# Layer 1: swapped weights for the rotation, two head layouts, selected-key scores turned, values of four heads in one pass

### Which function is being tuned?

```python
def _rope(x, cos, sin):
    x1, x2 = jnp.split(x, 2, axis=-1)
    return jnp.concatenate([x1 * c - x2 * s, x1 * s + x2 * c], axis=-1)
...
q = jnp.concatenate([q_nope, q_rope], axis=-1)          # q_rope = _rope(nq @ w_dq_rope)
k1 = jnp.concatenate([k_nope, k_rope], axis=-1)         # latent keys, k_rope shared by all heads
_, idx = jax.lax.top_k((x @ w_imp)[..., 0], 32)
sel = jnp.take_along_axis(x, jnp.sort(idx)[:, :, None], axis=1)
ks, vs = sel @ w_selk, sel @ w_selv                     # 32 selected keys, ks is rotated
kw, vw = x @ w_wink, x @ w_winv                         # kw is rotated
a1 = _attn(q, k1, v1, causal=True)
a2 = _attn(q, ks, vs, causal=False)
a3 = _attn(q, kw, vw, causal=True)
out = (g[:, 0] * a1 + g[:, 1] * a2 + g[:, 2] * a3) @ w_proj
```

### What does the change do?

The rotated halves are no longer swapped by VectorE across partitions: the projection is computed a second time for the 64 rotated dimensions with weights whose halves are exchanged (`wdqr`, `winkr`), into bank 7, one head in partitions 0 to 63 and the other in 64 to 127. For that, even heads keep their rotated dimensions in partitions 0 to 63 and odd heads in 64 to 127, with zeros in the 32 that are left over; the latent keys are stored in both layouts. VectorE makes one product with the cosines and one with the sines for a piece, and GpSimd adds head by head. The scores of the selected keys are computed with the keys as weights, four heads side by side in the partitions, copied by ScalarE and turned by two transposes. The units of a group are in another order, with the selected keys last. The values of the last 128 queries are multiplied for all four heads after the second of the two units; the turned probabilities have four buffers instead of two. The outputs of all groups lie in the two halves of bank 0. The diff, cut:

```diff
...
+    out["cos2"] = np.concatenate([np.concatenate([c.T, c.T, one]), np.concatenate([one, c.T, c.T])], 1).astype(np.float32)
+    out["sinT"] = np.concatenate([s.T, -s.T, s.T, -s.T]).astype(np.float32)
+    out["sinR"] = np.concatenate([-s.T, s.T, -s.T, s.T]).astype(np.float32)
...
-                pT = lsb("probT1", [P, 2, 512])
+                PR = 4
+                pT = lsb("probT1", [P, PR, 512])
+                s2T = lsb("s2T", [P, S])
...
-                GU = [(0, 0, 0), (1, 0, 0), (0, 1, 0), (1, 1, 0), (2, 0, 0), (0, 1, 2), (1, 1, 2)]
+                GU = [(0, 0, 0), (1, 0, 0), (0, 1, 0), (0, 1, 2), (1, 1, 0), (1, 1, 2), (2, 0, 0)]
+                VALUED_WITH = [0, 1, 2, 2, 3, 3, 4]
+                NV = max(VALUED_WITH) + 1
+                A_TURNED_KEYS = 5
...
                 def out_ps(g):
-                    return bank[7 * (g % 2)][:, 0:S]
+                    return bank[0][:, g % 2 * S:(g % 2 + 1) * S]
+
+                def beside_ps(g):
+                    return SPARE[:, 0:S]
...
+                def valued(u):
+
+                    g, n = divmod(u, NG)
+                    return g * NV + VALUED_WITH[n] + 1
...
                     kind, h = PIECES[i]
                     ps = bank[1][:].rearrange("p (h s) -> p h s", h=2)
-                    tmp, dst, n = (tk, k3T, QK) if kind[0] == "k" else (tq, qT, P)
-                    ins = dve.tensor_tensor(dst[:, g % 2, h:h + 2, :], ps[0:n], bc(cosT[0:n], 2), ALU.mult)
-                    for a in range(2):
-
-                        ins = dve.tensor_tensor(tmp[half(1 - a), h:h + 2, :], ps[half(a)], bc(sinT[half(a)], 2), ALU.mult)
-                    ins.then_inc(sem("turned"), 1)
-
-                def project(pe, g, i):
+                    tmp, dst = (tk, k3T) if kind == "k" else (tq, qT)
+                    dve.tensor_tensor(dst[:, g % 2, h:h + 2, :], ps, cos2, ALU.mult).then_inc(sem("scaled"), 1)
+                    dve.tensor_tensor(tmp[:, i % 2, :], bank[7][:, 0:S], sinR[:], ALU.mult).then_inc(sem("turned"), 1)
+
+                def project(pe, g, i, p):
 
                     kind, h = PIECES[i]
                     h += g % G1 * HG
+                    wt, wr, src = (wink, winkr, xnT[:]) if kind == "k" else (wdq, wdqr, ccT[0:QL, :])
+                    if p:
+                        pe.wait_ge(sem("scaled"), p)
                     for n in range(2):
-                        o = bank[1][:, n * S:(n + 1) * S]
-                        if kind == "k":
-                            mm = pe.matmul(o[0:QK, :], wink[:, (h + n) * QK:(h + n + 1) * QK], xnT[:], start=True, stop=True)
-                        else:
-                            mm = pe.matmul(o, wdq[:, (h + n) * P:(h + n + 1) * P], ccT[0:QL, :], start=True, stop=True)
+                        pe.matmul(bank[1][:, n * S:(n + 1) * S], wt[:, (h + n) * P:(h + n + 1) * P], src, start=True, stop=True)
+                    if p:
+                        pe.wait_ge(sem("turned"), p)
+                    for n in range(2):
+                        mm = pe.matmul(bank[7][n * ROPE:(n + 1) * ROPE, 0:S], wr[:, (h + n) * ROPE:(h + n + 1) * ROPE], src, start=True, stop=True)
                     mm.then_inc(sem("piece_ps"), 1)
 
                 def add_turned(pool, g, i, done):
 
                     kind, h = PIECES[i]
                     tmp, dst = (tk, k3T) if kind == "k" else (tq, qT)
-                    to = dst[0:ROPE, g % 2, h:h + 2]
-                    pool.tensor_tensor(to, to, tmp[:, h:h + 2], ALU.add).then_inc(sem(kind + "_added"), 1)
+                    for a in range(2):
+                        r = slice(a * ROPE, (a + 1) * ROPE)
+                        to = dst[r, g % 2, h + a]
+                        ins = pool.tensor_tensor(to, to, tmp[r, i % 2], ALU.add)
+                        if a == 0:
+                            ins.then_inc(sem(kind + "_even"), 1)
+                            pool.wait_ge(sem(kind + "_even"), done)
+                    ins.then_inc(sem(kind + "_added"), 1)
                     pool.wait_ge(sem(kind + "_added"), done)
...
                     def copy_probT(u):
                         n = 512 if UNITS[u][1] < 2 else 2 * P
                         act.wait_ge(sem("probT_ps"), u + 1)
-                        if u >= 2:
-                            act.wait_ge(sem("pv"), u - 1)
-                        act.activation(pT[:, u % 2, 0:n], bank[5 + u % 2][:, 0:n], ACT.Copy).then_inc(sem("probT"), 1)
+                        if u >= PR:
+                            act.wait_ge(sem("pv"), valued(u - PR))
+                        act.activation(pT[:, u % PR, 0:n], bank[5 + u % 2][:, 0:n], ACT.Copy).then_inc(sem("probT"), 1)
...
                     for i in range(LAST):
+                        if i in EVACUATE_AT:
+                            evacuate(EVACUATE_AT[i])
...
                         if 3 <= i < NU + 3:
                             copy_probT(i - 3)
+                        if i < NU and i % NG == A_TURNED_KEYS:
+                            act.wait_ge(sem("s2_ps"), i // NG + 1)
+                            act.activation(s2T[:], beside_ps(i // NG), ACT.Copy).then_inc(sem("s2T"), 1)
...
                         if k == 2:
-                            if g == 0:
-                                pe.wait_ge(sem("k2T"), 1)
-                            for n in range(T * HG):
-                                tt, h = divmod(n, HG)
-                                mm = pe.matmul(ps[:, n * KEEP:(n + 1) * KEEP], qT[0:QK, s, h, tt * P:(tt + 1) * P], k2T[:, g * HG + h, :], start=True, stop=True)
+                            pe.wait_ge(sem("s2T"), g + 1)
+                            for tt in range(T):
+                                mm = pe.transpose(ps[:, tt * P:(tt + 1) * P], s2T[:, tt * P:(tt + 1) * P], ident[:])
...
-                                    mm = pe.matmul(ps[:, o:o + kn], qT[:, s, n, t * P:(t + 1) * P], k1T[:, 0:kn], start=False, stop=True, skip_group_check=True)
+                                    mm = pe.matmul(ps[:, o:o + kn], qT[:, s, n, t * P:(t + 1) * P], k1T[:, n % 2, 0:kn], start=False, stop=True, skip_group_check=True)
                                 else:
-                                    mm = pe.matmul(ps[:, o:o + kn], qT[0:QK, s, n, t * P:(t + 1) * P], k3T[:, s, n, 0:kn], start=False, stop=True, skip_group_check=True)
+                                    mm = pe.matmul(ps[:, o:o + kn], qT[:, s, n, t * P:(t + 1) * P], k3T[:, s, n, 0:kn], start=False, stop=True, skip_group_check=True)
                         mm.then_inc(sem("scores"), 1)
+
+                    def selected(g):
+
+                        if g == 0:
+                            pe.wait_ge(sem("k2T"), 1)
+                            pe.wait_ge(sem("extra"), len(EXTRA))
+                        if g == 2:
+                            pe.wait_ge(sem("uk"), 1)
+                        if g == 3:
+                            pe.wait_ge(sem("latT"), 1)
+                        for h in range(HG):
+                            mm = pe.matmul(beside_ps(g)[h * KEEP:(h + 1) * KEEP, :], k2T[:, g * HG + h, :], qT[:, g % 2, h, :], start=True, stop=True)
+                        mm.then_inc(sem("s2_ps"), 1)
...
                     def values(u):
                         g, k, t, h = UNITS[u]
+                        if t and h == 0:
+                            return
                         pe.wait_ge(sem("probT"), u + 1)
-                        if g >= 2 and u % NG == 0:
-
-                            pe.wait_ge(sem("otT"), g - 1)
+                        if g and u % NG == 0:
+
+                            pe.wait_ge(sem("otT"), g)
                         if u == 0:
                             pe.wait_ge(sem("values"), len(VALUES))
-                        if u == 4:
-                            pe.wait_ge(sem("extra"), len(EXTRA))
                         o, last = out_ps(g), u % NG == NG - 1
                         if k == 2:
-                            mm = pe.matmul(o, v2[:, g].rearrange("p h v -> p (h v)"), pT[:, u % 2, 0:S], start=False, stop=False, skip_group_check=True)
+                            mm = pe.matmul(o, v2[:, g].rearrange("p h v -> p (h v)"), pT[:, u % PR, 0:S], start=False, stop=last, skip_group_check=True)
                         elif t == 0:
                             for n in range(HG):
-                                mm = pe.matmul(o[n * VH:(n + 1) * VH, 0:P], vv[:, k, 0, g * HG + n, :], pT[:, u % 2, n * P:(n + 1) * P],
+                                mm = pe.matmul(o[n * VH:(n + 1) * VH, 0:P], vv[:, k, 0, g * HG + n, :], pT[:, u % PR, n * P:(n + 1) * P],
                                                start=u % NG == 0, stop=False, skip_group_check=True)
                         else:
                             for j in range(T):
-                                for n in range(2):
-                                    hh, b = h + n, n * T + j
```

(78 more changed lines are left out.)

91 lines of the change are left out of this document (39 added, 52 removed).

### Where does the old version spend its time?

One profiled execution on the slowest core, in us unless ns is written; L12 is line 12 of the kernel. 1 busy time (PEld: TensorE's weight loads), 2 busy tenths in 40 slices (PEclk: granted clock), 3 DMA queues, 4 the chain that ended last, 5 costly groups with the idle time before them and its releaser, 6 DMA issues. The chain is left out here.

```text
span 2082.2 us, 35325 instructions
## 1 busy us (share of the span) xinstructions
PE 1811.7 (87%) x12150; PEld 1445.3 (69%) x12150; DVE 1400.8 (67%) x3406; ACT 809.0 (39%) x2405; POOL 709.0 (34%) x919
## 2 busy tenths in 40 slices
PE   5766989898989898989688779898989899989997
PEld 4544767676767676767454458787878787878787
DVE  4545868686767776777566656676767676767676
ACT  1322646463646463646223223333333323333332
POOL 0013545453545453545322323222222222222222
PEclk9867999998999998999898879999999999999999
DMA  5000000000000000000210000000000000000000
GB/s 145 0 0 1 1 0 0 0 0 0 0 0 0 0 0 0 0 0 0 90 60 0 0 1 1 1 0 0 0 0 0 0 0 0 0 0 0 0 0 20
DMA packets 13500, 16.69 MB, mean 8 GB/s; under 512 B 5256, under 2 KB 11408, under 8 KB 13088
## 3 DMA queue, kind: packets, MB, share of 16 engines
q1 hardware_dynamic: 12512, 16.01, 2.4%
q10 hardware_dynamic: 960, 0.33, 0.1%
HBM read 15.29 MB, written 1.05 MB: 8 GB/s over the span
## 5 line engine op out<-in xcount | busy, mean ns | idle before, releaser
L1103 POOL TENSOR_TENSOR kk<-kk,edge 128x128 f32<-128x128 f32 x448 | 213.3, 477 | 630.3 <-PE bank L1209 621.8
L1050 DVE COPY_PREDICATED pT<-level,bank 128x256 f32<-128x256 uint32 x448 | 232.1, 518 | 158.6 <-PE bank L1209 154.2
L1736 ACT ACTIVATE sc<-bank,nmax 128x256 f32<-128x256 f32 (+1 forms) x512 | 209.6, 419 | 290.3 <-DVE nmax L1616 290.3
L1209 PE MATMUL bank<-qp,kk 128*128 128x128 f32 x1792 | 277.6, 283 | 23.3 <-DVE qp L1055 23.3
L1209 PEld LDWEIGHTS bank<-qp,kk 128*128 128x128 f32 x1792 | 244.0, 192 | 66.1 <-DVE qp L1055 46.5
L1534 POOL TENSOR_TENSOR sc<-sc,rr 128x512 f32<-128x512 f32 (+1 forms) x224 | 219.8, 983 | 165.4 <-DVE rr L1527 159.0
L1136 ACT ACTIVATE hm<-bank,b 128x256 f32<-128x256 f32 x256 | 121.1, 473 | 336.4 <-PE bank L1177 335.7
L1055 DVE TENSOR_TENSOR qp<-qp,edge 128x256 f32<-128x256 f32 x448 | 192.4, 429 | 0.0
L1616 DVE TENSOR_REDUCE nmax<-bank 128x2 f32<-128x512 f32 (+1 forms) x192 | 132.7, 691 | 45.5 <-PE bank L1819 39.5
L1177 PE MATMUL bank<-xnT,w 128*128 128x256 f32 x512 | 154.0, 383 | 0.0
L1401 POOL TENSOR_TENSOR k3T<-k3T,tk 64x512 f32<-64x512 f32 x66 | 83.1, 1259 | 182.3 <-DVE tk L1381 182.3
(11 more groups left out here) (340 smaller groups left out, 3719.3 us busy)
## 6 DMA issues: line engine op xcount, KB each, us to landing
w<-in_W SPq DMA_DIRECT2D x2, 2048.0 KB
wqkvg<-in_W_qkvg SPq DMA_DIRECT2D x1, 2048.0 KB
out_x<-x SPq DMA_DIRECT2D x1, 1024.0 KB, 5.1
level<-in_c_level SPq DMA_DIRECT2D x1, 896.0 KB
selk<-in_w_selk SPq DMA_DIRECT2D x1, 768.0 KB, 4.8
wink<-in_w_wink SPq DMA_DIRECT2D x1, 768.0 KB, 6.4
wdq<-in_w_dq SPq DMA_DIRECT2D x1, 576.0 KB, 5.4
up<-in_up2T SPq DMA_DIRECT2D x1, 512.0 KB, 4.0
```

Source lines behind the costliest of these rows:

```text
L1050: dve.copy_predicated(right, level[:, n - 1, :].rearrange("p (c h) -> p c h", h=h), ps[:, 0:S].rearrange("p (c h) -> p c h", h=h))
L1103: pool.tensor_tensor(k, k, two[:, :, 1:2].broadcast_to([P, S // (2 * h), h]), ALU.mult).then_inc(sem("keyed"), 1)
L1209: mm = pe.matmul(ps[:, t * P:(t + 1) * P], kk[:, s, t * P:(t + 1) * P], q, start=True, stop=True)
L1736: ins = act.activation(sc[:, i % RS, h * kn:(h + 1) * kn], ps[:, h * kn:(h + 1) * kn], ACT.Exp, bias=nmax[:, i % RS, h:h + 1], accum_out=r ...
```

### What were the times without the change?

| | |
|---|---|
| time, median of 3 runs | 2083.4 us (2079.33 to 2092.19) |
| time of the profiled execution | 2084.03 us |
| its span | 2082.2 us |
| TensorE busy, whole span | 1811.7 us (87%) |
| VectorE, ScalarE, GpSimd busy | 1400.8, 809.0, 709.0 us |
| mean granted clock | 0.938 |
| exponentials of layer 1 (first and last start) | 184.6 to 1009.7 us |
| stretch 80 to 990 us: TensorE, VectorE, ScalarE, GpSimd busy | 792.73, 646.01, 444.14, 410.06 us |

### Faster or slower?

New time over old: 1.0101, so slower.

The changed kernel takes 2106.42 us, median of 14 runs (2092.76 to 2111.13), against 2084.28 us for the kernel before (14 runs, 2078.11 to 2092.19). The ratio is 1.0101, with a 95% interval of 1.0085 to 1.0117: slower by 1%. The profiled execution took 2104.84 us, its span is 2103.0 us.

A forecast was written before the change was run, and what follows sets the result against it. TensorE was taken to bound the kernel. Per iteration, +0.6 us of its work, -3 for earlier queries, +1 for a new wait and -1 for a shorter last unit gave near -2.4, -20 us over eight: 2064 us, range 2036 to 2104.

The forecast's parts named there:

- queries that come sooner: Layer 1, second query projection's wait for VectorE (0.37 us) and the adds behind it: 3 us saved per iteration.
- the lighter last unit: End of a group in layer 1: a shorter last unit gives about 1 us per iteration.
- TensorE's work was to stay level: Layer 1, TensorE: +8 us rotated matmuls, -4.2 selected scores, -3.2 values, about +0.6 us per iteration.
- The rotated pair: Layer 1 projections: two overlapping 64-column matmuls taken at 0.5 us, 16 per iteration, +8 us.
- Scores of the selected keys: Layer 1: 1.81 us a group replaced by 0.5 us of scores and 0.24 of transposes, saving 4.2 us per iteration.
- Values of four heads: Layer 1: from 2 x 0.56 to 2 x 0.36 us, twice a group, -3.2 us per iteration.
- the sum: All the forecast's terms for layer 1 added up: near -2.4 us per iteration, -20 us over eight.
- TensorE sets the iteration: Layer 1: TensorE bounds the kernel, its instructions standing end to end inside a group.
- The wait for the copied scores: ScalarE's queue in layer 1: the copy of selected scores stands behind an exponential, a new wait of perhaps 1 us.
- The way to a slower kernel that was named: Layer 1: rotated pairs don't overlap and cost 0.96 us, +7.4 us more per iteration, ending at about 2120 us.

### Why was the prediction wrong?

The prediction was 2064 us (2036 to 2104), from 20 us less in layer 1, with chances of 0.43 for faster by over 1%, 0.38 for within 1% and 0.19 for slower; measured were 2106.4 us against 2084.3, 1% slower.

**Main cause.** The new rotation made the kernel slower. With the old rotation on VectorE and all else as changed it took 2052.5 us, 1.7% below the kernel before and 54 us below the changed one; with the new rotation and none of the other parts 2107.8, 0.9% above the kernel before. The rotation costs in two places. In layer 1 it puts the swap on TensorE, the engine that sets the iteration: sixteen pairs of rotated matmuls cost 9.8 us in the one iteration that was read closely (106.0 us near full clock, against 103.9 before), and wider weights for the selected keys 0.8, while turned scores and values of four heads give back 3.8 and 4.7. With the rotated matmuls left out the loop of layer 1 lost 88.7 us and the kernel took 2018.7. The other place is layers 2 and 3, whose instructions are unchanged. One profiled execution of each kernel, in us:

| kernel | loop of layer 1 | layer 2 | layer 3 |
|---|---|---|---|
| before | 859.9 | 190.4 | 854.7 |
| changed | 866.5 | 201.0 | 857.9 |
| changed, with the old rotation | 828.9 | 190.4 | 852.2 |
| before, with the new rotation | 864.5 | 201.0 | 859.9 |
| changed, rotated matmuls left out | 777.8 | 201.1 | 857.9 |
| changed, one of GpSimd's two sums left out | 852.0 | 191.7 | 858.7 |
| changed, with matmuls that fill the gap ahead of layer 2 | 872.4 | 192.0 | 860.4 |
| before, with GpSimd's program 22 instructions longer | 855.0 | 189.3 | 855.1 |

Between the first two rows layer 1 gives 6.5 us, and layers 2 and 3 give 14.0. Those 14 us come with the new rotation and not with the old one, and stay without the rotated matmuls; what in the new code brings them was not found.

**The steps that failed.**

- Layers 2 and 3 were put at nothing, without a reason. They took 14.0 of the 20.8 us between the profiled executions: layer 2 10.7, at a granted clock of 0.81 instead of 0.85, and layer 3 3.3, of which 2.9 are longer waits at the jump of its loop.
- In layer 1, 3 us an iteration were given for queries that come sooner. The waits that this could remove, of the query projections for VectorE and of the next group for GpSimd's sum, were 0.7 and 2.0 us in the iteration read closely, 2.7 in all, and 2.9 after the change. VectorE's wait did vanish. But GpSimd's two sums of 0.72 us replace one of 1.26, and the lighter last unit, for which another 1 us was given, leaves TensorE 1.2 us of work beside a chain of 2.9 us. TensorE's wait for those sums grew from 16.0 to 23.4 us over the loop. With one of the two sums left out it fell to 10.6 us, and the loop lost 14.5 us.
- TensorE's work was to stay level, +0.6 us an iteration. In the iteration read closely it rose by 4.6, and over the whole loop by 24.7 us, 3.1 an iteration. The rotated pair was taken at 0.5 us and costs 0.58, 9.8 us an iteration instead of 8. The wider weights for the selected keys, 0.8 us, were overlooked in the diff (a weight tile of 128 instead of 96 columns, 32 times). Scores of the selected keys: 4.2 us expected, 3.8 measured. Values of four heads: 3.2 expected, 4.7 measured, since a joint pass of 0.58 us replaces two of 0.56. These four come to +2.1 us; the other 2.5 are work that the sum did not touch, mostly at half clock.

**What was right, and what was luck.**

- TensorE sets the iteration: right, but not all of it. The kernel before waits 10.9 us in 103.9, and those waits grow when work is taken away and shrink when it is added. With the old rotation, 8.9 us less work gained 4.1 us; with the new rotation alone, 8.3 us more work cost 1.9.
- TensorE's waits fell by 2.4 us in the iteration read closely, near the 3 us of the sum, but by luck: not the queries gave them but shorter waits for ScalarE's copies of the turned probabilities (30.5 us over the loop before, 17.7 after) and less idle time ahead of the four small matmuls of the importance scores, for which the profile names no releaser (18.0 before, 5.6 after). Why these two shrank was not tested.
- The wait for the copied scores, priced at 1 us an iteration, is not there in the changed kernel, and costs 0.96 us in each group with the old rotation, where TensorE arrives earlier.
- TensorE's clock was not in the sum. With the new rotation alone one iteration stayed at a granted clock of 1.00. In the changed kernel it fell to half speed (1.2 of 2.4 GHz) for a part of the first and of the last tenth of the iteration, 0.84 on average in each; in the kernel before it did so in the last tenth alone. The Trainium skill (TensorE: Matmul & The Clock Gate, section HAM oscillation) tells that waits between bursts of matmuls bring the clock down and make the next burst slow; here the twelve instructions of the output projection behind the waits of the last units took 2.07 us instead of 1.44, which agrees. It does not set the two loops apart as a whole: over each the granted clock was 0.95.
- The way to a slower kernel that was named, rotated pairs without overlap at 0.96 us and 2120 us, did not happen: they overlap.

**How far the clock goes.** Each execution has its own mean granted clock, so executions with the same clock can be compared. At 0.935 three executions of the kernel before took 2084.9 to 2090.4 us and three of the changed one 2104.2 to 2104.8; at 0.930 two of each took 2096.7 and 2097.2 against 2108.1 and 2108.6; the fastest of each took 2076.6 us at 0.942 and 2092.8 at 0.941. That is 11 to 20 us at about the same clock, so a lower mean clock is not all of the 22 us; its median is 0.935 in 34 executions of the kernel before and 0.933 in 14 of the changed one. In which layers these executions differ is known only for the profiled ones. There the clock shows in layer 2: 201.0 us against 190.4. With filler matmuls ahead of it layer 2 took 192.0 us, but the kernel stayed at 2109.4, since other stretches were longer. What decides in which stretch the clock falls stays open.

### What carries over to other kernels?

Moving work from an engine with slack to the one that sets the time needs every microsecond of it paid back there, at prices taken from start-to-start distances; the relief of the other engine counts only as far as a wait for it stands in the timeline, so add up those waits first (here 2.7 us stood there, and 3 were counted on). A dense engine's waits are not fixed: saved work turns into waits where a chain over other engines (here product, product, two sums) has less beside it, so before lightening the last unit of a group, lay the chain that the next group waits for against the work that is left. Read the stages that the change does not touch as well: in the profiled executions two thirds of the loss lay there. Undo each part by itself: without the rotation, the other parts made the kernel 1.7% faster.

### What did the runs show of the hardware?

The same 676 TensorE instructions of layer 2 took 201.0 to 201.1 us in the three profiled executions with a granted clock of 0.81, and 189.3 to 192.0 us in the five with 0.85 to 0.87. Long jumps of its loop stood in kernels of both kinds. With 24 more matmuls in the 10 us ahead of it one kernel went from the first kind to the second, which fits that the clock depends on what TensorE did before; with one execution of each that is not shown.

The jump at the end of a loop depends on code of another engine: 22 more instructions of GpSimd, executed once at the very start, lengthened TensorE's longest wait at the loop of layer 2 from 1.8 to 2.1 us, and 21 fewer in the changed kernel brought it back from 2.1 to 1.8. In the changed kernel the page also counts 50 packets in one of the two instruction queues, against 14 before:

```profile
q14 instruction: 50, 0.41, 0.1%
q8 instruction: 15, 0.25, 0.1%
```

All the profiled kernels with 49 to 51 such packets took 857.9 us or more for layer 3, those with 14 or 15 took 852.2 to 855.1. GpSimd's longer code alone left it at 15, and with GpSimd's code shortened again it stayed at 49, so the reason lies elsewhere; where was not tried.
